# Own terms of two attention finishes moved to other engines

**Profiler page.** How to read it: one execution, slowest core, us unless ns; L and a number is a source line. 1 busy time by engine, 2 the same in 40 slices (tenths; PEclk the granted TensorE clock), 3 DMA queues, 4 the chain that set the end, 5 groups by cost and what they waited for, 6 DMA issues and landing times. The chain is left out here.

```text
span 2794.6 us, 38238 instructions
## 1 busy us (share of the span) xinstructions
PE 2169.5 (78%) x8773; PEld 1381.4 (49%) x8773; DVE 1943.6 (70%) x6179; ACT 1051.1 (38%) x2364; POOL 1766.7 (63%) x1841
## 2 busy tenths in 40 slices
PE   5999946667766898888878678888886688788882
PEld 2455524534434444433333456666664566566661
DVE  6999768877766335755575557777778567777777
ACT  1677640000001331000000456666661655656553
POOL 0677067777775055777777277777773477777760
PEclk8899968787888999755675768888887778877886
DMA  2222223333333375333343344444441444444431
GB/s 84 67 81 93 89 82 105 105 105 105 105 105 104 119 230 166 105 106 105 105 142 105 100 132 139 132 138 137 133 123 30 140 138 131 138 132 139 130 107 46
DMA packets 160647, 320.00 MB, mean 115 GB/s; under 512 B 34422, under 2 KB 99877, under 8 KB 160492
## 3 DMA queue, kind: packets, MB, share of 16 engines
q0 software_dynamic: 85120, 222.23, 28.3%
q1 hardware_dynamic: 73634, 94.14, 10.1%
q10 hardware_dynamic: 1738, 1.83, 0.2%
HBM read 261.64 MB, written 56.43 MB: 114 GB/s over the span
## 5 line engine op out<-in xcount | busy, mean ns | idle before, releaser
L2024 POOL DMA_INDIRECT p_rows<-node_table,by_dst_take x832 | 790.6, 950 | 342.8 <-issue 246.1
L2239 PE MATMUL p_bank<-p_rows,p_hots 128*128 128x272 f32 x1664 | 597.0, 501 | 73.6 <-DVE p_rows L2064 72.6
L2055 DVE TENSOR_TENSOR acc<-acc,p_bank 128x272 f32 x832 | 358.6, 431 | 250.6 <-issue 123.5
L871 POOL DMA_INDIRECT a_rows<-feature_table,by_src_take x416 | 398.4, 958 | 208.6 <-issue 120.3
L1862 POOL DMA_INDIRECT a_rows<-feature_table,by_src_take x416 | 401.8, 966 | 158.7 <-issue 125.0
L641 DVE TENSOR_TENSOR acc<-acc,a_bank 128x256 f32 x832 | 348.8, 419 | 189.4 <-PE a_bank L1962 126.3
L2239 PEld LDWEIGHTS p_bank<-p_rows,p_hots 128*128 128x128 f32 x1664 | 367.4, 241 | 189.3 <-issue 80.8
L1962 PE MATMUL a_bank<-a_rows,a_hots 128*128 128x256 f32 x832 | 376.6, 567 | 67.1 <-DMA a_rows<-feature_table,by_src_take 25.9
L617 DVE TENSOR_SCALAR a_hots<-col,by_src_local,weight 128x128 f32<-128x128 f32 x848 | 296.4, 351 | 103.8 <-issue 59.1
L903 PE MATMUL a_bank<-a_rows,a_hots 128*128 128x256 f32 x832 | 302.2, 487 | 81.5 <-DMA a_rows<-feature_table,by_src_take 46.1
L1962 PEld LDWEIGHTS a_bank<-a_rows,a_hots 128*128 128x128 f32 x832 | 177.6, 258 | 266.3 <-DVE a_hots L617 184.7
(11 more groups left out here) (453 smaller groups left out, 2986.1 us busy)
## 6 DMA issues: line engine op xcount, KB each, us to landing
p_lists<-local_rows SPq DMA_DIRECT2D x52, 512.0 KB
feature_table<-f_y SPq DMA_DIRECT2D x25, 896.0 KB, 4.1
feature_table<-a_y SPq DMA_DIRECT2D x25, 896.0 KB
a_rows<-feature_table,by_src_take POOLq DMA_INDIRECT x832, 2.7
p_rows<-node_table,by_dst_take POOLq DMA_INDIRECT x832
node_table<-h SPq DMA_DIRECT2D x10, 660.0 KB
x_sb<-in_x SPq DMA_DIRECT2D x1, 3072.0 KB
out<-x_sb SPq DMA_DIRECT2D x4, 640.0 KB
```

What stands on the lines that cost most here:

```text
L871: pool.indirect_dma_start(rows[:, c % RING, :], None, table, bass.IndirectOffsetOnAxis(ap=E.take[:, c:c + 1], axis=0)).then_inc(arrived[c ...
L2024: pool.indirect_dma_start(rows[:, c % SLOTS, 0:HROW], None, node_table, bass.IndirectOffsetOnAxis(ap=E.take[:, c:c + 1], axis=0)).then_inc ...
L2055: v.tensor_tensor(part, part, banks[c % BANKS][:, 0:ACCW], ALU.add).then_inc(added, 1)
L2239: pe.matmul(banks[c % BANKS][:, 0:ACCW], hot[:, c % SLOTS, :], rows[:, c % SLOTS, :], start=True, stop=True).then_inc(summed, 1)
```

**Timings so far.**

| What | us |
|---|---|
| median of 3 runs | 2803.18 (2796.66 to 2807.23) |
| the profiled execution, its own time | 2796.61 |
| its span | 2794.6 |
| first finish, from its first VectorE operation to its last | 2142.7 to 2191.0 |
| next pass begins on VectorE | 2194.7 |
| last finish, from its first VectorE operation to its last | 2749.0 to 2787.0 |
| busy: TensorE / VectorE / ScalarE / GpSimd | 2169.5 / 1943.6 / 1051.1 / 1766.7 |

**Task.**

```python
def _gat_conv(x, src, dst, W, a_src, a_dst, b, heads, out_c):
    h = (x @ W).reshape(n, heads, out_c)
    s = jnp.einsum('nhc,hc->nh', h, a_src)
    d = jnp.einsum('nhc,hc->nh', h, a_dst)
    e = jax.nn.leaky_relu(s[src] + d[dst], NEG_SLOPE)
    e_max = jax.ops.segment_max(e, dst, num_segments=n)
    e = jnp.exp(e - e_max[dst])
    denom = jax.ops.segment_sum(e, dst, num_segments=n)
    alpha = e / (denom[dst] + 1e-16)
    out = jax.ops.segment_sum(h[src] * alpha[:, :, None], dst, num_segments=n)
    return out.reshape(n, heads * out_c) + b
...
h = _gat_conv(x, src, dst, W1, att_src1, att_dst1, b1, heads=8, out_c=32)
h = jax.nn.relu(h)
out = _gat_conv(h, src, dst, W2, att_src2, att_dst2, b2, heads=1, out_c=256)
...
x = _layernorm(x + _L1_gnn_ref(x, ...), axis=-1)
```

**Change tried.** In the first finish GpSimd does nothing any more. VectorE forms the own products one block at a time, one block ahead of the add, and takes no copies of the projection out of PSUM; ScalarE takes all of them. The reciprocal of the weights is taken for two blocks first and for the rest behind the first finished block. In the last finish TensorE adds up `acc` times the identity and the block of `h` times a diagonal matrix of the own weights, in one of four PSUM banks; ScalarE makes the diagonals. VectorE reads the sum from PSUM and does the division and the residual in one operation. ScalarE normalises in one pass with scale and shift instead of two passes. The weights of the last finish are handled for one head instead of eight equal ones.

```diff
-def weigh_self(v, step, A, total, empty, weighed):
-    others, myself = A[:, :, CH:CH + HEADS], A[:, :, CH + HEADS:]
-    step(v.tensor_tensor(total[:, :, :], others, myself, ALU.add))
-    step(v.tensor_scalar(empty[:, :, :], total[:, :, :], 0.0, None, ALU.is_equal))
-    v.tensor_tensor(myself, myself, empty[:, :, :], ALU.add).then_inc(weighed, 1)
-    step(v.scalar_tensor_tensor(total[:, :, :], total[:, :, :], 1e-16, empty[:, :, :], ALU.add, ALU.add))
-    step(v.reciprocal(total[:, :, :], total[:, :, :]))
+def weigh_self(v, step, A, total, empty, weighed, heads, soon):
+    others, myself = A[:, :, CH:CH + heads], A[:, :, CH + HEADS:CH + HEADS + heads]
+    total, empty = total[:, :, 0:heads], empty[:, :, 0:heads]
+    step(v.tensor_tensor(total, others, myself, ALU.add))
+    step(v.tensor_scalar(empty, total, 0.0, None, ALU.is_equal))
+    v.tensor_tensor(myself, myself, empty, ALU.add).then_inc(weighed, 1)
+    step(v.scalar_tensor_tensor(total, total, 1e-16, empty, ALU.add, ALU.add))
+    step(v.reciprocal(total[:, 0:soon], total[:, 0:soon]))
...
 def finish_and_features(nc, S, sem, name, acc, h, bias, weights, table):
-    AHEAD = 3
+    SOON = 2
...
         def on_vector(b):
-            return b % F.U < 2
+            return False
...
-            @block.gpsimd
-            def _(pool):
-                pool.wait_ge(weighed, 1)
-                for a, z in SPANS:
-                    part = per_head(h[:, a:z, 0:CH])
-                    pool.tensor_tensor(part, part, wide(myself[:, a:z, :]), ALU.mult).then_inc(scaled, 1)
...
-                def take(b):
-                    v.wait_ge(F.made, b + 1)
-                    v.tensor_copy(h[:, b, 0:W], F.p_h[b % F.BANKS][:, :]).then_inc(F.made_out_v, 1)
+                def scale(b):
+                    part = per_head(h[:, b:b + 1, 0:CH])
+                    v.tensor_tensor(part, part, wide(myself[:, b:b + 1, :]), ALU.mult).then_inc(scaled, 1)
                 def finish(b):
-                    for n, (a, z) in enumerate(SPANS):
-                        if b == a:
-                            v.wait_ge(scaled, n + 1)
+                    v.wait_ge(scaled, b + 1)
                     step(v.tensor_tensor(result[:, b, :], result[:, b, :], h[:, b, 0:CH], ALU.add))
                     part = per_head(result[:, b:b + 1, :])
                     v.tensor_tensor(part, part, wide(total[:, b:b + 1, :]), ALU.mult).then_inc(ready, 1)
-                weigh_self(v, step, A, total, empty, weighed)
-                for b in range(BLOCKS + AHEAD):
-                    if b < BLOCKS:
-                        finish(b)
-                    if b >= AHEAD and on_vector(b - AHEAD):
-                        take(b - AHEAD)
+                weigh_self(v, step, A, total, empty, weighed, HEADS, SOON)
+                v.wait_ge(weighed, 1)
+                scale(0)
+                for b in range(BLOCKS):
+                    if b + 1 < BLOCKS:
+                        scale(b + 1)
+                    if b == SOON - 1:
+                        step(v.reciprocal(total[:, SOON:, :], total[:, SOON:, :]))
+                    finish(b)
...
 def finish_and_norm(nc, S, sem, name, x, acc, h, out):
+    TURNS = 4
...
+        own_weight = sb("own_weight", [P, TURNS, P])
+        p_sum = [ctx.enter_context(nc.psum_tensor(f"{name}sum{n}", [P, 512], FP32)) for n in range(TURNS)]
...
-                weigh_self(v, step, A, total, empty, weighed)
-                v.wait_ge(weighed, 1)
+                weigh_self(v, step, A, total, empty, weighed, 1, BLOCKS)
                 for n, (a, z) in enumerate(LAST_SPANS):
                     for b in range(a, z):
-                        ins = v.scalar_tensor_tensor(A[:, b, 0:CH], h[:, b, 0:CH], A[:, b, CH + HEADS:CH + HEADS + 1], A[:, b, 0:CH], ALU.mult, ALU.add)
-                    step(ins)
-                    for b in range(a, z):
-                        ins = v.scalar_tensor_tensor(x[:, b, :], A[:, b, 0:CH], total[:, b, 0:1], x[:, b, :], ALU.mult, ALU.add)
-                    step(ins)
+                        v.wait_ge(made, b + 1)
+                        v.scalar_tensor_tensor(x[:, b, :], p_sum[b % TURNS][:, 0:CH], total[:, b, 0:1], x[:, b, :], ALU.mult, ALU.add).then_inc(mixed, 1)
+                    v.wait_ge(mixed, z)
...
-                        v.reciprocal(root[:, p:q], root[:, p:q]).then_inc(noted, 1)
+                        step(v.reciprocal(root[:, p:q], root[:, p:q]))
+                        v.tensor_tensor(shift[:, p:q], down[:, p:q], root[:, p:q], ALU.mult).then_inc(noted, 1)
...
+            @block.tensor
+            def _(pe):
+                for b in range(BLOCKS):
+                    if b >= TURNS:
+                        pe.wait_ge(mixed, b - TURNS + 1)
+                    p = p_sum[b % TURNS][:, 0:CH]
+                    pe.matmul(p, S.ident[:, :], A[:, b, 0:CH], start=True, stop=False)
+                    pe.wait_ge(cut, b + 1)
+                    pe.matmul(p, own_weight[:, b % TURNS, :], h[:, b, 0:CH], start=False, stop=True).then_inc(made, 1)
...
             @block.scalar
             def _(act):
+                def spread(b):
+                    if b >= TURNS:
+                        act.wait_ge(made, b - TURNS + 1)
+                    act.mul(own_weight[:, b % TURNS, :], S.ident[:, :], A[:, b, SELF:SELF + 1]).then_inc(cut, 1)
+                act.wait_ge(weighed, 1)
+                for b in range(*LAST_SPANS[0]):
+                    spread(b)
                 for n, (a, z) in enumerate(LAST_SPANS):
+                    if n < FINAL:
+                        for b in range(*LAST_SPANS[n + 1]):
+                            spread(b)
                     act.wait_ge(noted, max(1, 2 * n))
                     act.activation(root[:, a:z], stats[:, a:z, 1], ACT.Sqrt, bias=S.eps[:, 0:1]).then_inc(rooted, 1)
-                    if n < FINAL:
-                        for b in range(a, z):
-                            act.activation(x[:, b, :], x[:, b, :], ACT.Identity, bias=down[:, b:b + 1]).then_inc(lowered, 1)
                     if n:
                         p, q = LAST_SPANS[n - 1]
                         act.wait_ge(noted, 2 * n + 1)
-                        act.wait_ge(lowered, q)
                         for b in range(p, q):
-                            act.mul(x[:, b, :], x[:, b, :], root[:, b:b + 1]).then_inc(normed, 1)
+                            act.activation(x[:, b, :], x[:, b, :], ACT.Identity, bias=shift[:, b:b + 1], scale=root[:, b:b + 1]).then_inc(normed, 1)
```

More of the change, by code:

```diff
@@ L1277, in finish @@
                     v.tensor_tensor(part, part, wide(total[:, b:b + 1, :]), ALU.mult).then_inc(ready, 1)
-                weigh_self(v, step, A, total, empty, weighed)
-                for b in range(BLOCKS + AHEAD):
-                    if b < BLOCKS:
-                        finish(b)
-                    if b >= AHEAD and on_vector(b - AHEAD):
-                        take(b - AHEAD)
-                v.wait_ge(F.made_out, sum(1 for b in range(BLOCKS) if not on_vector(b)))
-                v.wait_ge(F.made_out_v, sum(1 for b in range(BLOCKS) if on_vector(b)))
+                weigh_self(v, step, A, total, empty, weighed, HEADS, SOON)
[7 more added lines that the diff above has]
+                    finish(b)
+                v.wait_ge(F.made_out, BLOCKS)
                 F.own_logits(v, step)
@@ L1323, in finish_and_norm @@
 def finish_and_norm(nc, S, sem, name, x, acc, h, out):
-    own, weighed, noted, rooted, lowered, normed, normed_v, stored = (
-        sem(name + n) for n in ("own", "weighed", "noted", "rooted", "lowered", "normed", "normed_v", "stored"))
+    TURNS = 4
+    own, weighed, cut, made, mixed, noted, rooted, normed, normed_v, stored = (
+        sem(name + n) for n in ("own", "weighed", "cut", "made", "mixed", "noted", "rooted", "normed", "normed_v", "stored"))
     FINAL = len(LAST_SPANS) - 1
@@ L1336, in finish_and_norm @@
         parts, stats = sb("parts", [P, BLOCKS, 6]), sb("stats", [P, BLOCKS, 2])
-        root, down = sb("root", [P, BLOCKS]), sb("down", [P, BLOCKS])
+        root, down, shift = sb("root", [P, BLOCKS]), sb("down", [P, BLOCKS]), sb("shift", [P, BLOCKS])
+        own_weight = sb("own_weight", [P, TURNS, P])
+        p_sum = [ctx.enter_context(nc.psum_tensor(f"{name}sum{n}", [P, 512], FP32)) for n in range(TURNS)]
         A = blocks_of(acc)
```

**After the run.** New time over old: 0.9934, so faster.

| | before | after |
|---|---|---|
| median, us | 2800.52 (5 runs) | 2784.54 (5 runs) |
| ratio to before | 1 | 0.9934, 95% interval 0.9915 to 0.9953 |
| the profiled execution: its span, us | 2794.6 | 2782.7 |
| first finish, first VectorE operation to the first one of the own logits | 2142.67 to 2190.24: 47.57 | 2143.63 to 2181.30: 37.67 |
| last finish, first VectorE operation to the end of the span | 2748.99 to 2794.6: 45.61 | 2741.66 to 2782.7: 41.04 |

The kernel became faster by 0.66%, which is 18.5 us of 2800.5 (interval 13.2 to 23.8). The medians differ by 16.0 us. The two stages that were changed account for 9.90 + 4.57 = 14.5 us in the profiled executions. The rest of the span, whose code is the same, differs by 2.6 us the other way; between single profiled executions it varies by up to 14 us, as the table behind the experiments shows.

The account below looks back on a forecast made before the run. GpSimd, then TensorE bound the first finish and VectorE the last, where TensorE would bound after the change; 8.5 us plus 6 us make 14.5 us off 2803.2, about 2789 us, range 2781 to 2799.

Parts of the forecast that it names:

- First finish, forecast 8.5 us: First finish: 7.5 us from the sixth block's transposes coming earlier plus 1 us from the remaining 19 blocks.
- GpSimd bounds the beginning and TensorE the rest: First finish before the change: VectorE's add takes 2.56 us instead of 0.42 beside GpSimd; then TensorE's products set the pace.
- the sixth block 7.5 us earlier: First finish: the sixth block's transposes come near 2156, 7.5 us earlier, as TensorE's dense stretch starts near 2149.6 instead of 2157.
- the low clock last as long as before: First finish: TensorE's granted clock was assumed to stay low for as long as before the change.
- The remaining 19 blocks: First finish: blocks held up by VectorE's copies out of PSUM take 1.17 us each instead of 1.22, 1 us more gained.
- Last finish, forecast 6 us: Last finish: TensorE makes the last sum near 2778, where VectorE's last product ended at 2784; the end behind is unchanged.
- one of VectorE's two products per block away, up to 10 us: Last finish: VectorE bounds with products of 0.474 and 0.481 us per block; dropping one gives up to 10 us.
- TensorE would pace the stage: Last finish: TensorE's four records per block bound it, 1.03 us at full clock, about 1.9 at low; VectorE wants about 0.95.
- The step that ScalarE keeps up: Last finish: ScalarE keeps up, with 0.3 us for a diagonal and one normalising pass instead of two.
- The feared other side: Last finish: clock stays low throughout, 25 blocks at 1.9 us make it 13 us longer; the kernel ends near 2808.

**Why the forecast of about 14.5 us less held, and which of its steps did not.**

**The main cause.** In the first finish GpSimd formed the own products while VectorE added them, and for those 12.5 us VectorE's operations on two tiles took 2.45 to 2.56 us instead of 0.42 (only the first one, beside a shorter product of GpSimd, took 1.15). With GpSimd taken out that stage fell from 47.57 to 37.67 us, although VectorE took over 25 products. With the products put back on GpSimd and all else of the change kept, it took 45.72 us: 8.05 of the stage's 9.90 us hang on the products being off GpSimd. With GpSimd merely kept busy on data that nobody waits for, it took 46.83. With only the first finish changed, the kernel took 0.9963 of its time before (0.9942 to 0.9983), about 10 us less; the whole change gave 0.9934 (0.9915 to 0.9953).

This bears out the Trainium skill, "SBUF — State Buffer", section "Who interferes with whom": a VectorE instruction with two SBUF inputs contends with a GpSimd instruction that reads SBUF, one with a single input does not, and the port pair that the two engines share is an exclusive lock. The traces agree: VectorE got through about one operation per GpSimd instruction (2.45 to 2.56 us against GpSimd's 2.52 for a span of five blocks), and its reciprocal with one input kept its 1.3 us. What GpSimd itself loses is not shown, as no run has these products with VectorE at rest; a span of five took it 2.52 us beside two VectorE operations per block and 2.40, on other data, beside three.

**First finish, forecast 8.5 us, measured 9.9.** The forecast said that GpSimd bounds the beginning and TensorE the rest, and that was right. It had the sixth block 7.5 us earlier in the stage, and it came 8.25 earlier. The dense work of TensorE began 7.5 us earlier, 6.87 us into the stage instead of 14.41; the other 0.7 came from the clock. The forecast let the low clock last as long as before, where TensorE worked densely at 1.2 GHz from 2157.1 to about 2163; after the change it was dense from 2150.5 and had 2.4 GHz at about 2155. The remaining 19 blocks were forecast at 1.17 us each, 1 us less in all, and took 1.14, 1.6 us less than the 23.20 before; TensorE was busy in all 22 us of that stretch.

**The copies and the early reciprocal** have little of the gain: 1.85 us together with GpSimd still at work. The forecast gave 1 us to taking VectorE's copies away, and the 19 later blocks show 1.6: they took 21.61 us with the copies gone, whether GpSimd formed the products or not. The early reciprocal brought nothing while GpSimd worked (TensorE's dense work began 14.89 us into the stage, as before); what it brings with GpSimd at rest was not measured by itself.

**Last finish, forecast 6 us, measured 4.6.** The forecast took one of VectorE's two products per block away, up to 10 us, and gave 4 of them back because TensorE would pace the stage, at 1.9 us per block while its clock was low and at 1.03 later. In the first span TensorE did hold VectorE up, by 3.5 us, 2.4 of them while its clock was low (4.0 in all with the diagonals ahead). Two other steps were wrong and partly made up for each other.
- TensorE's pace at full clock was mis-sized. The 1.03 us came from a busy time of four records of 272 columns, 1.08 us (256 columns would make it 1.02), which holds the modelled tail of the last one. Back to back, the two records of a product took 0.43 us from start to start, so a block took 0.86. With the diagonals on time, VectorE set the pace from the second span on, 4.84 us for five blocks against 6.6 before.
- The step that ScalarE keeps up failed. Its load was fine, 1.58 us of diagonals, 0.30 of square root and 2.57 of normalising per span of five, 4.45 in all. Its order was not: diagonals for the next blocks stood behind the normalising of earlier ones. TensorE waited 4.1 us for diagonals, all but 0.3 of it behind such normalising and 2.66 in one piece near the end, and behind that wait it ran at 1.2 GHz for the last two blocks, whose products then took 0.85 instead of 0.43 us. With all diagonals made ahead, the stage took 39.06 instead of 41.04 us, which is 6.55 less than before the change.

The Trainium skill, "Perfetto Trace Analysis", section "Tensor Engine Instruction (MATMUL, LD_WEIGHTS)", calls ScalarE strictly first in, first out. The trace agrees: the two late diagonals start at 2768.90, as the five normalising passes from 2766.43 end (2.56 us).

**The feared other side**, a TensorE that stays at the low clock through the last finish and makes it 13 us longer, did not come. The granted clock was 0.62 of full from 2741 to 2745 and then 0.97 to 1.00 up to the late diagonals, with TensorE busy for 7.0 of 7 us, then 5.7 and 4.8 of 6. It was 0.50 from 2769.3 on, behind the 2.66 us in which TensorE stood idle.

**The total.** Stage by stage the change is worth 9.9 + 4.6 = 14.5 us, the same sum as the forecast's 8.5 + 6, one term too small and one too large. That the sum is met so closely is luck. The median, 2784.5 us against a forecast of 2789, lies in the range of 2781 to 2799. The ratio of the times says 18.5 with an interval of 13.2 to 23.8, so the stages explain it within its uncertainty.

**What to carry to other kernels.**

Where VectorE and GpSimd work at the same time, compare the duration of one VectorE instruction inside and outside of GpSimd's stretch: if an operation with two SBUF inputs goes from 0.42 to 2.5 us, work given to GpSimd can cost VectorE more time than it saves, and VectorE alone can be faster with more operations. Take the pace of back-to-back products from the distance of their starts and not from their busy time. On an engine that serves another one, ask for the order of its work as well as its sum: short operations that feed the next stage belong ahead of long ones that only finish the last.

**What was not expected of the hardware.**

- Normalising in one ScalarE pass with scale and bias both read from columns of SBUF took 588 ns (2.57 us for five), where a pass with one of them took 492 (2.09 for five). One pass replaced two, but costs 0.10 us more than either. The Trainium skill, "ScalarE: Activation LUTs", section "What ACT_TABLE_LOAD costs", says that each such operand adds about 93 ns; the trace agrees with 96.
- TensorE's clock came up sooner than forecast in both finishes. In the last one two records took 1.22 us at 2742.8 and 0.60 at 2745.5, 3.8 us after TensorE's start at 2741.7 (4.7 us in the kernel with all diagonals ahead), where the forecast had 5; the granted clock was 0.62 of full from 2741 to 2745 and 0.97 from 2745 to 2752.
- VectorE's last operation with the sum read from PSUM (479 ns, 2.19 us for five) costs nearly the same as with both tiles in SBUF (481 ns, 2.07 us for five), 0.02 us more per block in a row.
